# Routing weight rows of an expert layer spread over the partitions by SBUF-to-SBUF copies

## What was changed

`cT` is no longer stored to DRAM. Each of its 16 rows is copied by a DMA of its own from its one partition in SBUF to all 128 partitions of `c` (1 KB to each). `cT` gets two buffers, the semaphores that count the landed rows are kept per batch entry, and `hidden` waits for the four copies of a group. The buffer `yT` shares the memory of `s_shared`, and the DRAM tensor `mix` goes.

```diff
--- before.py
+++ after.py
@@ -547,10 +547,10 @@
     LAG = 3
     PAIR = 2 * T
 
-    def __init__(self, nc, ctx, x_sb, ew, k, gate_banks, up_banks, y_ps, t_ps, mix):
+    def __init__(self, nc, ctx, x_sb, ew, k, gate_banks, up_banks, y_ps, t_ps):
         super().__init__(nc, "e", ctx, ctx)
         sb, sem = self.sb, self.sem
-        self.x_sb, self.ew, self.k, self.mix = x_sb, ew, k, mix
+        self.x_sb, self.ew, self.k = x_sb, ew, k
         self.g_ps, self.u_ps, self.y_ps, self.t_ps = gate_banks, up_banks, y_ps, t_ps
         self.stats, self.mv, self.nrm = sb("stats", [P, TT, 6]), sb("mv", [P, TT, 2]), sb("nrm", [P, 2, TT])
         self.xn = sb("xn", [P, TT, DM])
@@ -558,18 +558,18 @@
         self.th, self.score, self.sel, self.left, self.chosen, self.comb = (
             sb(n, [P, TT, NE]) for n in ("th", "score", "sel", "left", "chosen", "comb"))
         self.top, self.total = sb("top", [P, TT, TOPK]), sb("total", [P, 2, TT])
-        self.cT = sb("cT", [NE, T])
+        self.cT = sb("cT", [NE, 2, T])
         self.c = sb("c", [P, NB, NE, T])
         self.cu = sb("cu", [P, 2, self.PAIR])
         self.s_shared = sb("s_shared", [P, T])
         self.h = sb("h", [P, self.RING, self.PAIR])
         self.h_hi, self.h_lo = sb("h_hi", [P, self.RING, self.PAIR], FP16), sb("h_lo", [P, self.RING, self.PAIR], FP16)
-        self.yT = sb("yT", [P, T])
+        self.yT = self.s_shared
         self.s = {n: sem(n) for n in (
             "stats_ready", "norm_ready", "xn_ready", "xT_ready", "x_hi_ready", "x_lo_ready", "gates_ready", "th_ready",
-            "comb_ready", "combT_ready", "cT_ready", "mix_stored", "g_ready", "u_ready", "s_ready", "cu_ready", "h_ready",
+            "comb_ready", "combT_ready", "cT_ready", "g_ready", "u_ready", "s_ready", "cu_ready", "h_ready",
             "h_hi_ready", "h_lo_ready", "y_ready", "yT_ready", "o_ready", "final_ready", "stored")}
-        self.c_loaded = [sem(f"c_loaded{q}") for q in range(NE // GROUP)]
+        self.c_loaded = [[sem(f"c_loaded{b}{q}") for q in range(NE // GROUP)] for b in range(NB)]
 
     def experts(self, s):
         return [NE] if s == 0 else [2 * s - 2, 2 * s - 1]
@@ -583,14 +583,10 @@
 
         b = j % NB
         y.eng.wait_ge(self.s["cT_ready"], j + 1)
-        y.eng.dma_start(self.mix[j], self.cT[:]).then_inc(self.s["mix_stored"], 16)
-        y.eng.wait_ge(self.s["mix_stored"], y.next(self.s["mix_stored"], 16))
         if j >= NB:
             y.eng.wait_ge(self.s["h_ready"], STEPS * (j - NB + 1))
-        for q, loaded in enumerate(self.c_loaded):
-            own = slice(q * GROUP, (q + 1) * GROUP)
-            y.eng.dma_start(self.c[:, b, own].rearrange("p e t -> p (e t)"),
-                            self.mix[j:j + 1, own].rearrange("o e t -> o (e t)").to_broadcast([P, GROUP * T])).then_inc(loaded, 16)
+        for e in range(NE):
+            y.eng.dma_start(self.c[:, b, e], self.cT[e:e + 1, j % 2].rearrange("e (o t) -> e o t", o=1).to_broadcast([1, P, T])).then_inc(self.c_loaded[b][e // GROUP], 16)
 
     def store(self, y, out, j):
         b = j % NB
@@ -640,7 +636,7 @@
 
     def read_c(self, a, j):
         a.eng.wait_ge(self.s["combT_ready"], j + 1)
-        self.nc.scalar.activation(self.cT[:], self.t_ps[0:NE, 0:T], ACT.Copy).then_inc(self.s["cT_ready"], 1)
+        self.nc.scalar.activation(self.cT[:, j % 2], self.t_ps[0:NE, 0:T], ACT.Copy).then_inc(self.s["cT_ready"], 1)
 
 
 
@@ -660,7 +656,7 @@
 
     def read_c_on_vector(self, v, j):
         v.eng.wait_ge(self.s["combT_ready"], j + 1)
-        self.nc.vector.tensor_copy(self.cT[:], self.t_ps[0:NE, 0:T]).then_inc(self.s["cT_ready"], 1)
+        self.nc.vector.tensor_copy(self.cT[:, j % 2], self.t_ps[0:NE, 0:T]).then_inc(self.s["cT_ready"], 1)
 
     def lower_x(self, v, j):
         b = j % NB
@@ -787,7 +783,7 @@
             self.nc.vector.tensor_tensor(h, u, self.s_shared[:], ALU.mult).then_inc(self.s["h_ready"], 1)
             return
         if s % 2 == 1:
-            v.eng.wait_ge(self.c_loaded[s // 2], v.next(self.c_loaded[s // 2], 16))
+            v.eng.wait_ge(self.c_loaded[b][s // 2], v.next(self.c_loaded[b][s // 2], 16 * GROUP))
         c = self.c[:, b, 2 * s - 2:2 * s].rearrange("p e t -> p (e t)")
         self.nc.vector.tensor_tensor(self.cu[:, n % 2], u, c, ALU.mult).then_inc(self.s["cu_ready"], 1)
         v.eng.wait_ge(self.s["cu_ready"], v.next(self.s["cu_ready"]))
@@ -1084,7 +1080,7 @@
         v.link(self.nc.vector.tensor_tensor(own, self.tail_ps[b][:, T:T + TT * DM].rearrange("p (a d) -> p a d", a=TT), own, ALU.add))
 
 
-def program(nc, x, w, out, mix, b_rows):
+def program(nc, x, w, out, b_rows):
     ctx, early = ExitStack(), ExitStack()
     with ctx:
         own = Part(nc, "own", ctx, ctx)
@@ -1098,7 +1094,7 @@
         k = Constants(nc, ctx)
         aw = AttentionWeights(nc, ctx)
         ew = ExpertWeights(nc, ctx)
-        experts = Experts(nc, ctx, x_sb, ew, k, gate_banks=bank[0:2], up_banks=bank[2:4], y_ps=bank[4], t_ps=bank[6], mix=mix)
+        experts = Experts(nc, ctx, x_sb, ew, k, gate_banks=bank[0:2], up_banks=bank[2:4], y_ps=bank[4], t_ps=bank[6])
         with early:
             ew.hold_raw(early)
             mw = MambaWeights(nc, early, ctx)
@@ -1575,9 +1571,8 @@
     x_in = nc.dram_tensor("x", [NB, T, DM], FP32, kind="ExternalInput").ap()
     w = {n: nc.dram_tensor("w_" + n, m.shape, FP32, kind="ExternalInput").ap() for n, m in weights.items()}
     out = nc.dram_tensor("out", [NB, T, DM], FP32, kind="ExternalOutput").ap()
-    mix = nc.dram_tensor("mix", [2 * NB, NE, T], FP32, kind="Internal").ap()
     b_rows = nc.dram_tensor("b_rows", [NB, NS, T], FP32, kind="Internal").ap()
-    program(nc, x_in, w, out, mix, b_rows)
+    program(nc, x_in, w, out, b_rows)
     shared = {"w_" + n: m for n, m in weights.items()}
     maps = [{"x": np.ascontiguousarray(x[c * NB:(c + 1) * NB]), **shared} for c in range(CORES)]
     r = run(nc, maps, core_ids=list(range(CORES)))
```

## The computation

```python
x = x + _L0_attn_a_ref(_layernorm(x), ...)   # Mamba
x = x + _L0_ffn_ref(_layernorm(x), ...)      # experts
x = x + _L0_attn_b_ref(_layernorm(x), ...)   # attention
x = x + _L0_ffn_ref(_layernorm(x), ...)      # experts, same weights

def _L0_ffn_ref(x, gate_w, expert_bias, w_gate, w_up, w_down, shared_gate_w, shared_up_w, shared_down_w):
    E, K, ROUTE_SCALE = 16, 8, 2.826
    scores = sigmoid(einsum('bsd,ed->bse', x, gate_w))
    _, inds = top_k(scores + expert_bias, K)
    selected = take_along_axis(scores, inds, axis=-1)
    selected = selected / selected.sum(axis=-1, keepdims=True) * ROUTE_SCALE
    combine = einsum('bske,bsk->bse', one_hot(inds, E), selected)
    h = silu(einsum('bsd,eid->bsei', x, w_gate)) * einsum('bsd,eid->bsei', x, w_up)
    ye = einsum('bsei,edi->bsed', h, w_down)
    y = einsum('bsed,bse->bsd', ye, combine)
    return y + shared_expert(x)
```

## The kernel as it stood

| | us |
|---|---|
| median of 3 runs | 271.75 (269.8 to 272.11) |
| span of the profiled execution, slowest core | 269.5 |
| spans of the 8 cores in it | 261.9 to 269.5 |
| busy: TensorE, VectorE, ScalarE, GpSimd | 196.5, 198.3, 144.7, 116.3 |
| share of the 16 DMA engines in use by the queue | 22.6% |
| the chain that ended last | VectorE 36%, TensorE 30%, issue 14%, DMA 10% |

### Profiler output for the unedited kernel

The page is one execution under the profiler, slowest core; times in us unless marked ns, Lnnn a source line. Parts: engine busy times, 40 slices in busy tenths (PEclk is TensorE's granted clock), DMA queues, the critical chain, the costliest instruction groups (busy, mean ns, idle before and its releaser), DMA issues.

```text
span 269.5 us, 3240 instructions; the slowest of 8 cores (261.9 to 269.5 us)
## 1 busy us (share of the span) xinstructions
PE 196.5 (73%) x1152; PEld 121.9 (45%) x1152; DVE 198.3 (74%) x340; ACT 144.7 (54%) x216; POOL 116.3 (43%) x145
## 2 busy tenths in 40 slices
PE   6486565958675648969997756727886598785993
PEld 6364342522241313758884421213143257774881
DVE  2469999999989993578689867677744549972671
ACT  1136794358253420535662517999989945453551
POOL 5283298658886500557568403220000105442552
PEclk9978595688998897979999975557555579999799
DMA  6992760062000001800900000000000053006200
GB/s 76 234 286 106 227 215 2 10 226 78 0 0 0 0 2 22 292 0 6 308 5 0 0 0 2 0 0 2 0 2 0 0 179 137 0 5 255 75 2 19
DMA packets 7649, 18.71 MB, mean 69 GB/s; under 512 B 1249, under 2 KB 3154, under 8 KB 7634
## 3 DMA queue, kind: packets, MB, share of 16 engines
q1 hardware_dynamic: 7634, 18.51, 22.6%
HBM read 18.15 MB, written 0.36 MB: 69 GB/s over the span
## 4 chain that ended last, share of the span: by engine, by line
DVE 36%; PE 30%; issue 14%; DMA 10%; SPq 3%; POOL 3%; ACT 2%; POOLq 0%; DVEq 0%
PE pair L707 9%; DVE m_h L525 6%; DMA ew_raw_gate_up<-w_gate_up 5%; DVE a_d L991 4%; DVE m_hc L532 4%; PE bank L983 3%; PE bank L720 3%; DVE e_cu L792 3%; PE pair L1029 3%; DMA m_b_sb<-b_rows 2%; DVE e_xn L653 2%; DVE e_h L795 2%; PE bank L369 2%; DMA e_c<-mix 2%; DMA mix<-e_cT 1%
## 5 line engine op out<-in xcount | busy, mean ns | idle before, releaser
L775 POOL TENSOR_TENSOR e_h_lo<-e_h,e_h_hi 128x512 f16<-128x512 f32 (+1 forms) x36 | 39.7, 1106 | 46.1 <-ACT e_h_hi L755 46.1
L307 POOL TENSOR_TENSOR m_h<-m_b_sb,m_dx 128x512 f32<-128x512 f32 x30 | 43.7, 1481 | 21.4 <-DVE m_hc L532 12.1
L707 PE MATMUL pair<-e_x_hi,ew_gate_up_hi 128*128 128x256 f16 x136 | 38.2, 281 | 3.2 <-DVE e_h L795 3.2
L707 PE MATMUL pair<-e_x_lo,ew_gate_up_hi 128*128 128x256 f16 x136 | 38.3, 281 | 0.0
L707 PE MATMUL pair<-e_x_hi,ew_gate_up_lo 128*128 128x256 f16 x136 | 38.2, 281 | 0.0
L369 PE MATMUL bank<-m_hc,const_ident 128*128 128x512 f32 x64 | 37.2, 716 | 0.0
L434 ACT ACTIVATE pair<-m_delta,mw_small 128x255 f32<-128x255 f32 x56 | 23.2, 461 | 23.9 <-DVE m_h L525 23.9
L792 DVE TENSOR_TENSOR e_cu<-pair,e_c 128x512 f32<-128x512 f32 x32 | 21.9, 686 | 19.1 <-PE pair L707 13.4
L749 ACT ACTIVATE pair<-pair 128x512 f32<-128x512 f32 x32 | 18.6, 582 | 27.2 <-PE pair L707 27.2
L525 DVE TENSOR_TENSOR_SCAN m_h<-pair,m_h 128x1024 f32<-128x1024 f32 x14 | 31.9, 2277 | 0.0
L755 ACT ACTIVATE e_h_hi<-e_h 128x512 f16<-128x512 f32 (+1 forms) x36 | 21.6, 601 | 7.4 <-DVE e_h L795 7.1
(11 more groups left out here) (219 smaller groups left out, 382.8 us busy)
## 6 DMA issues: line engine op xcount, KB each, us to landing
e_c<-mix SPq DMA_DIRECT2D x16, 512.0 KB, 6.1
m_b_sb<-b_rows SPq DMA_DIRECT2D x8, 512.0 KB, 7.2
ew_raw_gate_up<-w_gate_up SPq DMA_DIRECT2D x4, 512.0 KB, 11.5
ew_raw_down<-w_down SPq DMA_DIRECT2D x2, 384.0 KB, 12.6
mw_conv_rows<-w_conv_rows SPq DMA_DIRECT2D x1, 640.0 KB, 7.7
ew_raw_down<-w_down SPq DMA_DIRECT2D x1, 320.0 KB, 12.6
own_x<-x SPq DMA_DIRECT2D x2, 128.0 KB, 6.1
mw_in_w<-w_in_w SPq DMA_DIRECT2D x1, 256.0 KB, 8.2
```

What stands on the lines that cost most here:

```text
L307: ins = self.nc.gpsimd.tensor_tensor(self.h[:, pair % 4, :, c], self.b_sb[:, 2 * m:2 * m + 2], self.dx[:, b, c:c + 1].to_broadcast([P, 2, ...
L707: ins = self.nc.tensor.matmul(bank[:, k * T:(k + 1) * T], w[:, e, side], x[:, b], start=(i == 0), stop=(i == 2))
L775: self.nc.gpsimd.tensor_tensor(self.h_lo[:, k, own], self.h[:, k, own], self.h_hi[:, k, own], ALU.subtract).then_inc(self.s["h_lo_ready"], 1)
```

## Measured

Change in run time: +70.7%.

| | before | after |
|---|---|---|
| median, us | 271.13 (269.8 to 272.11, 4 runs) | 462.73 (462.24 to 463.92, 4 runs) |
| ratio, 95% interval | | 1.7074 (1.6997 to 1.7151) |
| span of the profiled execution, us | 269.5 | 460.3 |
| spans of the 8 cores, us | 261.9 to 269.5 | 458.9 to 460.3 |
| VectorE idle for rows of `c`, us | 5.5, once | 215.1, 16 times |

The kernel is 1.71 times as slow. The page of the kernel after: first the DMA lines of its 40 slices (11.5 us each), then the chain that ended last, then the group of the product with `c` (idle time and its releaser at the end), then the issues of the copies (KB each, median us from issue to landing).

The account below looks back on a forecast made before the run. The prediction took reads of a single SBUF partition, at about one DMA engine's rate, to bound the expert batches. Near 270 us plus 240 us of delay gave 510 us, taken as 505 us, range 266 to 530.

Parts of the forecast that it names:

- the rival: Expert batches: one partition feeds sixteen engines at 100 GB/s or more, only the last batch's hand-over shortens, 267.5 us; chance 0.24.
- The backlog: Row copies of batches 0 and 1 queue up together, ending near 268, about 120 us later; batches 2 and 3 likewise.
- The mis-sized term: Row copies of one expert batch: 2.1 MB from single partitions take an estimated 83 us, not some 8.
- One partition: Source of each row copy in SBUF: a single way out, as wide as about one DMA engine, 25.4 GB/s.
- the sum of 510: Whole kernel: near 270 us plus 240 us of delay from the slow row copies; 505 us was taken.
- The gain that was meant: Last expert batch: without store, wait and HBM read, some 4 us of VectorE's 5.47 us idle return, about 267.5 us.

## Afterwards

### Why the prediction was right, and where its size was off

It was forecast that the kernel becomes much slower, 505 us in a range of 266 to 530, because all sixteen DMA engines would read one SBUF partition at a time; measured were 462.73 us. The range also took in the rival, a kernel a little faster than before, so lying inside it says little; what the runs bear out is the direction and the cause.

**The main cause is the shared source of the reads.** With the sixteen copies of a batch reading one partition each, four rows (512 KB to write) took 16.9 us, 31.0 GB/s, and VectorE sat idle for them 215.1 us, against 5.5 us before. With only the source moved to DRAM, a store and sixteen single-row loads of the same 1 KB packets, the kernel took 272.12 us, as before (ratio 0.9991, 0.9947 to 1.0035). With only the source spread over 128 partitions of SBUF, the weights themselves left out, it took 265.35 us. So neither the packet size, nor the number of DMAs, nor the new semaphores, nor the memory shared by two buffers, nor SBUF as a source accounts for it.

**The backlog, as forecast, runs through both batches of a layer.** It was said that batches 0 and 1 share one backlog, and that each of the two layers is delayed by the same amount. The product of step 7 in batch 1 started at 146.67 us before and at 241.67 us after, 95.0 us later; that of the last batch moved from 259.69 to 450.29 us, by 190.6 us in all, so 95.6 us for the second layer. The two products in VectorE's timeline of the kernel before:

```profile
146.67 0.68 DVE L792 TENSOR_TENSOR e_cu<-pair,e_c 128x512 f32<-128x512 f32 x1
...
259.69 0.69 DVE L792 TENSOR_TENSOR e_cu<-pair,e_c 128x512 f32<-128x512 f32 x1 [0.55 <-PE pair L707]
```

**The mis-sized term is the time of a batch: the copies do overlap.** One partition's way out was taken to be as wide as one busy DMA engine, 25.4 GB/s (248 GB/s at a DMA share of 0.61, by sixteen), with the rows strictly one after another. That made 83 us of a batch and 120 us of delay per layer. Measured were 67.6 us per batch (four groups of 16.9) and 95 us per layer. Two layers too long by some 25 us each make up the 47 us between the sum of 510 and the measured 463. The mean of 31.0 GB/s, though, is a mixture. Stretches of the changed kernel (busy us of the engines, granted clock, DMA share, GB/s):

```profile
110.00:188.00 78.00, 27.71 (x164) 19.85 (x163) 16.68 (x36) 11.07 (x21) 12.94 (x14) 0.67 0.79 31
...
126.00:138.00 12.00, 6.80 (x31) 4.32 (x29) 2.88 (x4) 2.08 (x4) 2.83 (x3) 0.64 0.80 28
140.00:142.00 2.00, 0.00 (x0) 0.00 (x0) 0.60 (x1) 0.00 (x0) 0.00 (x0) 0.50 0.76 52
143.00:154.00 11.00, 6.01 (x42) 4.48 (x42) 2.16 (x7) 2.38 (x5) 4.26 (x4) 0.81 0.82 28
155.00:157.50 2.50, 0.00 (x0) 0.00 (x0) 0.00 (x0) 0.00 (x0) 0.00 (x0) 0.50 0.57 58
160.00:172.00 12.00, 5.78 (x38) 4.31 (x38) 2.24 (x3) 2.07 (x4) 2.05 (x2) 0.78 0.81 27
173.00:175.00 2.00, 0.00 (x0) 0.00 (x0) 0.69 (x1) 0.00 (x0) 0.00 (x0) 0.50 0.74 47
176.00:188.00 12.00, 7.78 (x48) 5.79 (x46) 1.44 (x3) 2.88 (x6) 2.99 (x3) 0.78 0.82 27
189.00:191.50 2.50, 0.00 (x0) 0.00 (x0) 0.40 (x1) 0.00 (x0) 0.00 (x0) 0.50 0.69 58
```

While rows of one group of four are read, 27 to 28 GB/s are moved. Around the moments when a group's last row has landed and VectorE goes on (products at 141.40, 157.59, 174.30 and 191.10 us) it is 47 to 58 GB/s: the end of one group and the start of the next run side by side. The issues show the same: a long one lasts 4.92 us for 128 KB, 26.6 GB/s, and one in four only some 2.5 us. So the width of the way out was nearly right, 25.4 beside 26.6 to 28. At 26.6 GB/s without overlap a batch would take an estimated 79 us; the rest of the way to 67.6 us is overlap at the changes of group, which the sum put at nothing.

**"One partition" was too narrow a name for what is shared.** Had each partition its own limit, the order of the rows could not matter, since in both orders neighbouring copies read different partitions. With the order 0, 4, 8, 12, 1, ... the kernel took 339.39 us and a group 8.9 us, 58.9 GB/s. So the limit belongs to a group of neighbouring partitions. That the rate jumps every four rows in the order 0, 1, 2, 3, 4, ... says that the groups are 0 to 3, 4 to 7 and so on; with groups of eight neighbours it would jump every eight. The Trainium skill, "SBUF — State Buffer", section "Door 1: The DMA port swizzle", says so: partitions 0 to 3 (with 32 to 35) have one port for DMA, 4 to 7 another, and a port gives about 27.2 GB/s. The trace agrees with both, with a step every four rows and 27 to 28 GB/s inside a group. Four ports side by side would by that page of the Trainium skill be an estimated 109 GB/s; in this kernel the order 0, 4, 8, 12, 1, ... gave 58.9, as much as about two groups at a time. Why the overlap isn't fuller is left open. With 7.9 us from issue to landing and a copy every 2.2 us, some 3.5 copies were under way at a time; whether more of them would raise the rate was not tried.

**The limit is one of bytes.** With 512 B in place of 1 KB per packet a group took 8.3 us in place of 16.9, at 32 GB/s, and the kernel took 326.79 us, near the 330 us expected of a limit of bytes; a limit of packets would have left it at 463 us.

**The gain that was meant is small, and the slow reads bury it.** It was reckoned that without the store some 4 us of the last batch's 5.47 us of idle time come back, 267.5 us in all. Where there was no store and the reads were spread over 128 partitions, that wait was 1.85 us, 3.6 us less, and the kernel took 265.35 us against 271.8, 0.9766 of before (0.9713 to 0.9819). Whether it is faster by a full 2% these runs leave open, and it isn't usable, as it leaves the weights out. The gain is 2.8 us more than the wait explains; of that, about 1.2 us show as a smaller distance between the products after the wait (243.11 to 256.29 us, before 247.28 to 261.65 us), and the rest was not traced. In the other three batches of the kernel before VectorE did not wait for rows, so there was nothing more to win there, and all four were exposed to the slow reads.

TensorE also slowed down. Its mean granted clock between 110 and 188 us was 0.67 after, so that stretch mixed its two levels, 1.2 and 2.4 GHz, where between 126 and 135 us of the kernel before it was 1.00, the upper level. The engine sat idle for most of that stretch, 27.7 us busy of 78. Its products with the expert weights took 355 ns each on average, before 281 ns. This cost little of the 191 us: at the sixteen products that open a group it was the DMA that ended VectorE's wait.

### What to carry to other kernels

Before broadcasting from SBUF by DMA, count the places that the reads come from, not the engines that make them: the destination may span all 128 partitions, and the copy still runs at 27 to 28 GB/s while every read goes to one group of four partitions. A round trip through DRAM, which costs a store and a wait (3.9 us from the store's issue to the first load's in the last batch of the kernel before), was faster by a wide margin, 272.12 us in place of 462.73: there 128 reads of one DRAM row, 128 KB, landed 3.5 us after their issue (median). If single partitions have to be read, order the copies so that neighbours in the queue come from different groups: that alone brought this kernel from 462.73 to 339.39 us. A DMA share near 0.8 beside a rate near 30 GB/s, and issues that last up to 4.9 us, are how such a queue looked in this profile.

### What the hardware showed that was not expected

The order of the DMAs in one queue changed the rate from 31.0 to 58.9 GB/s, with the same sixteen sources and bytes. The sync queue took the first copies at once (0.56 and 0.59 us per issue) and was then held back to 4.2 us a copy on average; with 15.4 us from issue to landing, about 15.4 / 4.2 = 3.7 copies were under way at a time. One issue in four was shorter, 2.56 us beside 4.92, in step with the source's change of group every four rows, and at these changes 47 to 58 GB/s were moved in place of 27 to 28. And many reads of one DRAM row are no such bottleneck: with single-row loads from DRAM the median time from issue to landing was 3.5 us, against 15.4 us from one SBUF partition and 2.1 us from 128 of them.
